# Last eight lead units on two banks in turn, and two down products ahead of the last lead product

## The chip, the cores and the metric

The kernel runs on the 8 cores of one Trainium2 chip. Each core computes one half (256 tokens) of one of the 4 batches and there is no traffic between the cores. A time is device microseconds of the slowest core, from the start to the end of one execution. The engines of a core are named as in the profile: PE (TensorE), DVE (VectorE), ACT (ScalarE), POOL (GpSimd), SP (SyncE, which issues the transfers).

## The reference

A state-space layer (Mamba) over the context, gated by the normed input, and then a mixture of eight experts with a shared one:

```
u = silu(conv(in_proj(ctx)) + conv_b)
delta = softplus(dt_proj(x_proj(u)[:16]) + b);  B, C = rest of x_proj(u)
state = state * exp(delta * A) + delta * u * B        # over 512 tokens
y = (state . C + D * u) * silu(layernorm(x))
x = x + tanh(g0) * y
x = x + tanh(g1) * moe(layernorm(x))                  # gelu(x wd + bd) * share, times wu, top 2 of 8, plus shared
```

All of it is float32. A core with the second half of the tokens needs the state at token 256. It isn't scanned: it is a sum over the first 256 tokens of exp(A * sum of later deltas) * delta * u * B. These are the "leads".

## The kernel before

The 512 channels are 4 chunks c of 128. **Leads**: 32 units, in the order chunk, group g of 4 states, half t of the 256 lead tokens (`LEADS`). For unit i, PE makes the exponent with one 128x512 product (`arg(i)`, L1202) into a PSUM bank, ACT takes its exp in place (`exp_unit(i)`, L797), DVE multiplies it by delta * u into an SBUF ring of six (`multiply_unit(i)`, L961), and PE sums two units over the tokens (`sum_lead(s)`, L1218, needs multiplies up to 2s + 1). Units rotate over three banks, `LEAD_BANKS = (5, 6, 7)`, so arg i waits for multiply i - 3. After the last sum of a chunk ACT evacuates the sums (L789), PE picks the states out (`pick_states(c)`, L1231), DVE makes the start states h0 (`start_states(c)`, L970, "start c" below), and POOL adds them to the first column of the states ("inject c", L685).

**Scans**: 16 blocks of states, 4 to a chunk, each in two halves h = 0 to 31. POOL makes dt * u * B (`outer`, L668), ACT the decays (two exps of 128x255 to a half, L818) into banks 1 to 3, DVE scans a half (L981), and POOL (blocks 5, 8 and 15: DVE) multiplies by C (`weigh`, L692). PE folds the four blocks of a chunk ("skip c", L1250, and then "fold c", L1260), and DVE gates the result into x2 ("gate c", two steps, L997 and L1001).

**Experts**: `down(e, c)` (L1315) is the product of expert e's down weights and chunk c of x2, accumulated over the chunks. With `DOWN_BANKS = (5, 5, 6, 6, 7, 7, 0, 0, 3)`, experts 4 and 5 share bank 7, 0 and 1 bank 5, 2 and 3 bank 6. The first product into a lead bank waits for the last multiply that reads it, and each waits for its chunk of x2. After the last x2 come the norm, gelu and the up products (L1368).

Each engine works through its own queue in a fixed order, written out by hand in `order_on_pe`, `order_on_act`, `order_on_dve` and `order_on_pool`. On DVE around the change the order is: multiply 24, scan 14, multiply 25, start 2, scan 15, multiply 26, scan 16, multiply 27, scan 17, multiply 28, scan 18, multiply 29, gate 0, scan 19, multiply 30, scan 20, multiply 31, scan 21, gate 1, scan 22, start 3, scan 23, scan 24. On ACT, exp k + 3 stands at the place of multiply k, and the decays of half h + 3 behind scan h, so behind exp 31 come the decays of halves 21, 22 (with a small exp of 128x16 ahead of it, L803) and 23, and then the evacuation of the last lead sum. The ordering on PE between lead 26 and fold 1 is in the rows of the section on the change.

Of the kernel before, what the change touches and what calls it, by code (L numbers as in the profile page):

```python
# [11 lines left out]
P = 128  # L12
# [22 lines left out]
LEADS = [(c, g, t) for c in range(NW) for g in range(GROUPS) for t in range(TT)]  # L35
# [30 lines left out]
DU_ON_PE = {2: 3, 3: 5}  # L66
DU_ON_ACT = {2: 4, 3: 7}
SUMS_FIRST = True
DOWN_BEFORE_FOLD = 5
DOWN_BEFORE_STATES = 6  # L70
ROWS_FROM = 22
# [42 lines left out]
def order_on_act():  # L114
# [15 lines left out]
    for what, k in order_on_dve():  # L130
        if what == "multiply":
# [6 lines left out]
            if k == DU_ON_ACT[3]:  # L138
                yield "du", 3
            if k % UNITS == UNITS - 1 and k < len(LEADS) - 1 and SUMS_FIRST:  # L140
                yield "sums", k // UNITS
            if k + EXPS_AHEAD < len(LEADS):
                yield "exp", k + EXPS_AHEAD
            if k % UNITS == UNITS - 1 and k < len(LEADS) - 1 and not SUMS_FIRST:
                yield "sums", k // UNITS
# [57 lines left out]
def order_on_pe():  # L203
    pairs = len(LEADS) // 2
    per_chunk = UNITS // 2
    yield "arg", 0
    yield "du", 0
    yield "arg", 1
    yield "arg", 2
    yield "du", 1  # L210
    yield "arg", 3
    yield "sum", 0
    for m in range(2, pairs):
        if m == DU_ON_PE[3]:
            yield "du", 3
        yield "arg", 2 * m
        if m == DU_ON_PE[2]:
            yield "du", 2
        if (m - 2) % per_chunk == per_chunk - 1:
            yield "pick", (m - 2) // per_chunk  # L220
        yield "arg", 2 * m + 1
        yield "sum", m - 1
        if m == FOLD_FIRST_AT:
            yield "skip", 0
            yield "fold", 0
    yield from (("down", (e, 0)) for e in (4, 5, 0, 1))
    yield "sum", pairs - 1
    yield "skip", 1
    yield "fold", 1
    yield "pick", NW - 1  # L230
    yield from (("down", (e, 0)) for e in (2, 3))
    yield from (("down", (e, 0)) for e in (6, 7))
    yield "tokens", 0
    yield "squares", 0
    yield from (("down", (e, 1)) for e in range(0, DOWN_BEFORE_FOLD))
    yield "skip", 2
    yield "fold", 2
    yield from (("down", (e, 1)) for e in range(DOWN_BEFORE_FOLD, 8))
    yield "tokens", 1
    yield "squares", 1  # L240
    yield "skip", NW - 1
    yield from (("down", (e, 2)) for e in range(0, DOWN_BEFORE_STATES))
    yield "tokens", 2
    yield "squares", 2
    yield "fold", NW - 1
    yield "turn", 0
    yield "turn", 1
    yield "turn", 2
    yield "tokens", 3
    yield from (("down", (e, 2)) for e in range(DOWN_BEFORE_STATES, 6))  # L250
    yield "squares", 3
    yield from (("down", (e, 2)) for e in range(6, 8))
    yield from (("down", (e, 3)) for e in range(0, 1))
    yield "spread", 0
    yield "turn", 3
    yield from (("down", (e, 3)) for e in range(1, 3))
    yield "spread", 1
    yield from (("down", (e, 3)) for e in range(3, 8))
    yield from (("down", (NX, c)) for c in range(0, NW))
# [5 lines left out]
DT_BANKS = IN_BANKS  # L265
DUT_BANK = 4
LEAD_BANKS = (5, 6, 7)
DECAY_BANKS = (1, 2, 3)
TWO_FROM = 24
LEAD_SUM_BANK = 0  # L270
# [3 lines left out]
DOWN_BANKS = (5, 5, 6, 6, 7, 7, 0, 0, 3)  # L274
# [22 lines left out]
def conv_steps(c, d):  # L297

    return sum(e < TAPS - 1 for _, e in CONV_ORDER[:CONV_ORDER.index((c, d)) + 1])


def decay_before(h):

    return h - (len(DECAY_BANKS) if h < TWO_FROM + 2 else 2)


def halves_weighed(h):

    return sum(i // HALVES in WEIGHED_ON_DVE for i in range(h))
# [7 lines left out]
def mamba_moe_kernel(nc, xz, xT, ctxT, per_partition, in_wT, dt_wT, dt_b, down_w, down_rows, up_w, up_b, out):  # L317
    bc_dram = nc.dram_tensor("bc_scratch", (2 * NS, HALF), F32, kind="Internal").ap()

    with ExitStack() as ctx:  # L320
# [3 lines left out]
        def sem(name):  # L324
            return ctx.enter_context(nc.semaphore(name))

        ps = ctx.enter_context(nc.psum_tensor("ps", [P, 8, BANK], F32))
# [69 lines left out]
        def decay_bank(h):  # L397
            return ps[:, DECAY_BANKS[h % len(DECAY_BANKS) if h < TWO_FROM else (h - TWO_FROM) % 2], :]

# [104 lines left out]
        lead_ready = sem("lead_ready")  # L504
# [210 lines left out]
        def _(act):  # L715
# [77 lines left out]
            def exp_unit(i):  # L793

                act.wait_ge(arg_done, i + 1)
                bank = ps[:, LEAD_BANKS[i % len(LEAD_BANKS)], :]
                nc.scalar.activation(bank, bank, ACT.Exp).then_inc(lead_exp, 1)  # L797

            def exp_first(c):
# [5 lines left out]
            def exp_decay(i):  # L805
# [5 lines left out]
                if k == 0:  # L811
                    if h < len(DECAY_BANKS):
                        act.wait_ge(decay_cleared, h + 1)
                    elif decay_before(h) // HALVES in WEIGHED_ON_DVE:
                        act.wait_ge(decay_cleared, len(DECAY_BANKS) + halves_weighed(decay_before(h) + 1))
                    else:
# [72 lines left out]
        def _(dve):  # L889
# [11 lines left out]
            for c, d in CONV_ORDER:  # L901
                if d == 1:
                    dve.wait_ge(u_begun, c + 1)
                else:
                    dve.wait_ge(conv_step, conv_steps(c, d - 1))
                ins = nc.vector.scalar_tensor_tensor(u[:, c, d:], ps[:, IN_BANKS[c], 0:L - d], conv_taps[:, c, TAPS - 1 - d:TAPS - d],  # L906
                                                     u[:, c, d:], ALU.mult, ALU.add)
                ins.then_inc(u_summed if d == TAPS - 1 else conv_step, 1)
# [39 lines left out]
            def clear_decay(h):  # L948

                if h < len(DECAY_BANKS):  # L950
                    dve.wait_ge(delta_kept, DT_BANKS.index(DECAY_BANKS[h]) + 1)
                    dve.wait_ge(du_ready, DT_BANKS.index(DECAY_BANKS[h]) + 1)
                nc.vector.memset(decay_bank(h).rearrange("p (s l) -> p s l", l=HALF)[:, :, 0:1], 0.0).then_inc(decay_cleared, 1)

            def multiply_unit(i):
                c, g, t = LEADS[i]
                dve.wait_ge(lead_exp, i + 1)
                dve.wait_ge(dut_ready, c + 1)
                if i >= LEAD_RING:
                    dve.wait_ge(lead_summed, (i - LEAD_RING) // TT + 1)  # L960
                nc.vector.tensor_tensor(lead[:, i % LEAD_RING].rearrange("p (n e) -> p n e", e=P),  # L961
                                        ps[:, LEAD_BANKS[i % len(LEAD_BANKS)], :].rearrange("p (n e) -> p n e", e=P),
                                        du_t[:, t, None, c * P:(c + 1) * P].broadcast_to([P, GROUP, P]),
                                        ALU.mult).then_inc(lead_ready, 1)
            def start_states(c):
# [157 lines left out]
            for t in range(TT):  # L1123
                for e in range(NE):
                    n = NE * t + e
# [8 lines left out]
        def _(pe):  # L1134
# [53 lines left out]
            def arg(i):  # L1188

                c, g, t = LEADS[i]  # L1190
                pe.wait_ge(suffix_ready, c + 1)
                pe.wait_ge(diag_a_ready, c + 1)
                bank = LEAD_BANKS[i % len(LEAD_BANKS)]
                if i >= len(LEAD_BANKS):
                    pe.wait_ge(lead_ready, i - len(LEAD_BANKS) + 1)
                elif bank == BT_BANK:
                    pe.wait_ge(bt_ready, TT)
                elif bank == MEAN_BANK:
                    pe.wait_ge(mean_kept, 1)
                elif bank == STAT_BANK:  # L1200
                    pe.wait_ge(means_ready, 1)
                nc.tensor.matmul(ps[:, bank, :], suffix[:, c, t * P:(t + 1) * P],  # L1202
                                 diag_a[:, c, g * GROUP:(g + 1) * GROUP, :].rearrange("p n e -> p (n e)"),
                                 start=True, stop=True).then_inc(arg_done, 1)
# [99 lines left out]
            def down(e, c):  # L1304
                pe.wait_ge(down_loaded, DMA * N_DOWN)
                pe.wait_ge(x2_ready, c + 1)
                if c == 0:
                    if DOWN_BANKS[e] == PICK_BANKS[-1]:
                        pe.wait_ge(h0_ready, NW)
                    if DOWN_BANKS[e] in LEAD_BANKS:  # L1310
                        pe.wait_ge(lead_ready, max(i for i in range(len(LEADS)) if LEAD_BANKS[i % len(LEAD_BANKS)] == DOWN_BANKS[e]) + 1)
                    if DOWN_BANKS[e] == TOKEN_BANK:
                        pe.wait_ge(norm_step, NORM_MEAN)
                at = e % 2 * HALF if e < NX else 0
                last = nc.tensor.matmul(ps[:, DOWN_BANKS[e], at:at + HALF], w_down[:, c, e, :], x2[:, c, :],  # L1315
                                        start=c == 0 and (e == NX or e % 2 == 0), stop=c == NW - 1 and (e == NX or e % 2 == 1))
                if c == NW - 1:
                    last.then_inc(down_done, 1)
# [26 lines left out]
            for t in range(TT):  # L1345
                tile = slice(t * P, (t + 1) * P)
                for e in range(NE):
                    n = NE * t + e
                    bank = UP_BANKS[n % len(UP_BANKS)]
# [94 lines left out]
```

## Time and profile before

| | |
|---|---|
| median of 3 runs | 139.27 us (139.04 to 151.02) |
| the profiled execution: time | 139.23 us |
| its span, slowest core (6) | 137.5 us (cores: 136.4 to 137.5) |
| PE busy | 118.4 us (86%) |
| DVE busy | 112.7 us (82%) |
| POOL busy | 100.4 us (73%) |
| ACT busy | 84.4 us (61%) |
| granted TensorE clock | 1.00 on core 6, 0.996 to 1.000 over all |

The span runs from the first to the last instruction of a core; 139.23 us is the device time of the same execution. A busy time includes matmuls that overlap their neighbours slightly. A timeline row gives the start, the length from the first instruction's start to the last one's end, and in brackets how long the engine was idle before it and what ended that. An f32 product is two passes on PE, so an arg is "x2", two downs are "x4" and four picks are "x8".

### The profile page before, as it was taken

Reading aid. Unit: us, or ns where it says so; the run is one execution under the profiler, and the core shown is the slowest. Engines: PE = TensorE matmul, PEld = TensorE weight load, DVE = VectorE, ACT = ScalarE, POOL = GpSimd, SP = SyncE. Lnnn points to the kernel's source line nnn. Section 1 sums busy time; section 2 is a strip of 40 time slices with the busy share of each in tenths; the row PEclk is TensorE's granted clock in tenths of the full one; section 3 lists DMA queues with packets and bytes.
Section 4 is the critical chain, followed back from the end, with each engine's and each line's share of the span. In section 5 each row is a group of like instructions: output and inputs, shape, how many; then the busy total and the mean of one; then the engine's idle time right before and its main releaser. Section 6 shows DMA issues by size and latency. Waiting matters only on the chain.

```text
span 137.5 us, 2218 instructions; the slowest of 8 cores (136.4 to 137.5 us)
## 1 busy us (share of the span) xinstructions
PE 118.4 (86%) x724; PEld 64.0 (47%) x724; DVE 112.7 (82%) x190; ACT 84.4 (61%) x177; POOL 100.4 (73%) x81
## 2 busy tenths in 40 slices
PE   6979977879998988885679976989699999999990
PEld 6624604434435322531144424568498688444430
DVE  6008993799999999999999999389895389989872
ACT  3119549996686679999794595548995154531000
POOL 5699986709995999799999999999993028720000
PEclk9999999999999999999999999999999999999999
DMA  3999700478959244499931197000000000000202
GB/s 111 202 260 319 296 5 10 153 105 208 333 142 324 79 83 76 88 293 266 307 66 53 57 324 307 5 0 0 0 5 0 0 2 0 0 5 0 76 0 76
DMA packets 5775, 15.94 MB, mean 116 GB/s; under 512 B 586, under 2 KB 1386, under 8 KB 5124
## 3 DMA queue, kind: packets, MB, share of 16 engines
q1 hardware_dynamic: 5764, 15.80, 39.6%
q8 instruction: 6, 0.10, 0.3%
q14 instruction: 5, 0.04, 0.1%
HBM read 11.05 MB, written 0.56 MB: 84 GB/s over the span
## 4 chain that ended last, share of the span: by engine, by line
PE 33%; POOL 27%; DVE 20%; issue 8%; DMA 4%; ACT 4%; SPq 1%; DVEq 0%; POOLq 0%
POOL states L692 12%; PE ps L1368 11%; PE ps L1315 7%; POOL diag_a L668 7%; DVE u L906 6%; POOL states L668 6%; DMA states<-in_ctxT 4%; PE ps L1202 4%; DVE states L981 4%; DVE lead L961 3%; PE ps L1260 3%; DVE z L931 2%; POOL z_gate L645 2%; PE ps L1371 1%; PE ps L1218 1%
## 5 line engine op out<-in xcount | busy, mean ns | idle before, releaser
L1202 PE MATMUL ps<-diag_a,suffix 128*128 128x512 f32 x64 | 33.9, 626 | 3.0 <-DVE lead L961 2.1
L668 POOL TENSOR_TENSOR states<-dd_own,b_own 128x1024 f32<-128x1024 f32 x12 | 28.1, 2362 | 4.3 <-DMA dd_own<-dd 4.3
L818 ACT ACTIVATE ps<-dd_own,per_p 128x255 f32<-128x255 f32 x64 | 28.0, 469 | 4.1 <-DVE states L981 3.6
L797 ACT ACTIVATE ps<-ps 128x512 f32<-128x512 f32 x32 | 18.7, 585 | 10.9 <-PE ps L1202 10.9
L981 DVE TENSOR_TENSOR_SCAN states<-ps,states 128x512 f32<-128x512 f32 x20 | 24.2, 1210 | 0.0
L692 POOL TENSOR_TENSOR states<-states,c_own 128x1024 f32<-128x1024 f32 x10 | 23.6, 2380 | 0.0
L961 DVE TENSOR_TENSOR lead<-ps,du_t 128x512 f32<-128x512 f32 x32 | 21.5, 673 | 0.3 <-ACT ps L797 0.2
L1315 PE MATMUL ps<-x,w_down 128*128 128x256 f32 x72 | 17.8, 387 | 1.4 <-DVE lead L961 0.7
L1202 PEld LDWEIGHTS ps<-diag_a,suffix 128*128 128x128 f32 x64 | 10.0, 189 | 12.9 <-issue 11.9
L1368 PE MATMUL ps<-w_up,diag_a 128*128 128x512 f32 x36 | 15.9, 592 | 0.0
L1315 PEld LDWEIGHTS ps<-x,w_down 128*128 128x128 f32 x72 | 13.0, 190 | 4.2 <-issue 2.8
L648 POOL TENSOR_TENSOR diag_a<-ident,per_p 128x2048 f32<-128x2048 f32 x4 | 14.3, 3608 | 0.6 <-ACT per_p L720 0.6
L1218 PE MATMUL ps<-lead,b_t 128*32 128x128 f32 x256 | 10.3, 278 | 4.8 <-DVE lead L961 4.8
L1218 PEld LDWEIGHTS ps<-lead,b_t 128*32 128x32 f32 x256 | 6.0, 108 | 17.1 <-DVE lead L961 14.1
L1130 DVE SCALAR_TENSOR_TENSOR z<-ps,gated_share,z 128x512 f32<-128x512 f32 x16 | 12.0, 750 | 1.5
L906 DVE SCALAR_TENSOR_TENSOR u<-ps,per_p,u 128x511 f32<-128x511 f32 (+2 forms) x12 | 8.2, 744 | 5.7 <-ACT u L724 5.6
L1368 PEld LDWEIGHTS ps<-w_up,diag_a 128*128 128x128 f32 x36 | 6.8, 190 | 7.7 <-issue 5.7
L668 POOL TENSOR_TENSOR diag_a<-dd_own,b_own 128x1024 f32<-128x1024 f32 x4 | 9.5, 2386 | 0.0
L712 POOL TENSOR_TENSOR diag_a<-diag_a,dd 128x256 f32<-128x256 f32 x9 | 6.3, 729 | 3.9 <-ACT dd L874 2.3
L1148 PE MATMUL ps<-states 128*128 128x512 f32 x16 | 7.5, 615 | 1.0 <-DMA states<-in_ctxT 1.0
L981 DVE TENSOR_TENSOR_SCAN diag_a<-ps,diag_a 128x512 f32<-128x512 f32 x6 | 7.2, 1220 | 0.9 <-ACT ps L818 0.6
L692 POOL TENSOR_TENSOR diag_a<-diag_a,c_own 128x1024 f32<-128x1024 f32 x3 | 7.1, 2417 | 0.0
(141 smaller groups left out, 176.4 us busy)
## 6 DMA issues: line engine op xcount, KB each, us to landing
dd_own<-dd SPq DMA_DIRECT2D x16, 256.0 KB, 4.8
w_down<-in_down_w SPq DMA_DIRECT2D x2, 1152.0 KB, 10.6
states<-in_down_rows SPq DMA_DIRECT2D x1, 2048.0 KB, 9.3
w_up<-in_up_w SPq DMA_DIRECT2D x1, 1280.0 KB
z<-in_xz SPq DMA_DIRECT2D x1, 1024.0 KB, 10.5
w_up<-in_up_w SPq DMA_DIRECT2D x1, 1024.0 KB
states<-in_in_wT SPq DMA_DIRECT2D x2, 256.0 KB, 3.7
states<-in_ctxT SPq DMA_DIRECT2D x2, 256.0 KB, 4.7
```

Of the source, the lines that this page charges most:

```text
L648: nc.gpsimd.tensor_tensor(diag_a[:, c], ident[:, None, :].broadcast_to([P, NS, P]), a_neg[:, c, :, None].broadcast_to([P, NS, P]), ALU.mul ...
L668: nc.gpsimd.tensor_tensor(block_states(j).rearrange("p (s l) -> p s l", l=HALF), dd_own[:, j % DD_RING, 1, None, :].broadcast_to([P, OWN, ...
L692: nc.gpsimd.tensor_tensor(block_states(j), block_states(j), c_own[:], ALU.mult).then_inc(weighed_pool, 1)
L797: nc.scalar.activation(bank, bank, ACT.Exp).then_inc(lead_exp, 1)
L818: nc.scalar.activation(decay_bank(h)[:, k * HALF + 1:(k + 1) * HALF], dd_own[:, j % DD_RING, 0, 1:HALF], ACT.Exp, scale=a_own[:, j, s:s + ...
L906: ins = nc.vector.scalar_tensor_tensor(u[:, c, d:], ps[:, IN_BANKS[c], 0:L - d], conv_taps[:, c, TAPS - 1 - d:TAPS - d], u[:, c, d:], ALU. ...
L961: nc.vector.tensor_tensor(lead[:, i % LEAD_RING].rearrange("p (n e) -> p n e", e=P), ps[:, LEAD_BANKS[i % len(LEAD_BANKS)], :].rearrange(" ...
L981: nc.vector.tensor_tensor_scan(to, decay_bank(h), half_states(h), 0.0, ALU.mult, ALU.add).then_inc(scanned, 1)
L1202: nc.tensor.matmul(ps[:, bank, :], suffix[:, c, t * P:(t + 1) * P], diag_a[:, c, g * GROUP:(g + 1) * GROUP, :].rearrange("p n e -> p (n e) ...
L1218: last = nc.tensor.matmul(ps[n * BLOCK:(n + 1) * BLOCK, LEAD_SUM_BANK, g * P:(g + 1) * P], b_t[:, t, g * GROUP + n:g * GROUP + n + 1].broa ...
L1315: last = nc.tensor.matmul(ps[:, DOWN_BANKS[e], at:at + HALF], w_down[:, c, e, :], x2[:, c, :], start=c == 0 and (e == NX or e % 2 == 0), s ...
L1368: last = nc.tensor.matmul(o, h[:, e, tile], w_up[:, e, :], start=True, stop=e < NX)
```

## The change

Leads 24 to 31 use banks 5 and 6 in turn. Leads 24 and 25 fall on banks 5 and 6, as before. From 26 on, arg i waits for multiply i - 2. Bank 7 is last used by lead 23, so `down(4, 0)` and `down(5, 0)` can be issued ahead of arg 31, and no longer stand between sum 14 and sum 15.

```diff
+EARLY_DOWN_AT, EARLY_DOWN = 15, (4, 5)
+DOWN_BEFORE_LAST_SUM = (0, 1)
...
+        if m == EARLY_DOWN_AT:
+            yield from (("down", (e, 0)) for e in EARLY_DOWN)
         yield "arg", 2 * m + 1
         yield "sum", m - 1
...
-    yield from (("down", (e, 0)) for e in (4, 5, 0, 1))
+    yield from (("down", (e, 0)) for e in DOWN_BEFORE_LAST_SUM)
     yield "sum", pairs - 1
...
 LEAD_BANKS = (5, 6, 7)
+TWO_LEADS_FROM = 24
...
+def lead_bank(i):
+
+    if i < TWO_LEADS_FROM:
+        return LEAD_BANKS[i % len(LEAD_BANKS)]
+    return LEAD_BANKS[(i - TWO_LEADS_FROM) % 2]
+
+
+def lead_before(i):
+
+    return max((k for k in range(i) if lead_bank(k) == lead_bank(i)), default=None)
+
+
+def last_lead(bank):
+
+    return max(k for k in range(len(LEADS)) if lead_bank(k) == bank)
...
-                bank = LEAD_BANKS[i % len(LEAD_BANKS)]
-                if i >= len(LEAD_BANKS):
-                    pe.wait_ge(lead_ready, i - len(LEAD_BANKS) + 1)
+                bank = lead_bank(i)
+                if lead_before(i) is not None:
+                    pe.wait_ge(lead_ready, lead_before(i) + 1)
...
-                        pe.wait_ge(lead_ready, max(i for i in range(len(LEADS)) if LEAD_BANKS[i % len(LEAD_BANKS)] == DOWN_BANKS[e]) + 1)
+                        pe.wait_ge(lead_ready, last_lead(DOWN_BANKS[e]) + 1)
```

PE's queue at the end of the leads, in the kernel before (arg 28 and 29, sum 13, arg 30 and 31, sum 14, down 4, 5, 0 and 1, sum 15, skip 1):

```order
L1202 MATMUL ps<-diag_a,suffix 128x512 x2
L1218 MATMUL ps<-lead,b_t 32x128 x8
L1202 MATMUL ps<-diag_a,suffix 128x512 x2
L1218 MATMUL ps<-lead,b_t 32x128 x8
L1315 MATMUL ps<-x,w_down 128x256 x4
L1218 MATMUL ps<-lead,b_t 32x128 x8
L1250 MATMUL ps<-u,diag_d 128x256
```

The same place of PE's queue in the changed kernel, with the semaphores that each waits for (22 lines further down in the file: L1224 is arg, L1240 a lead sum, L1337 a down product, L1272 skip):

```order
L1224 MATMUL ps<-diag_a,suffix 128x512 [waits lead_ready,diag_a_ready,suffix_ready]
L1337 MATMUL ps<-x,w_down 128x256 [waits lead_ready,x2_ready,down_loaded] x2
L1224 MATMUL ps<-diag_a,suffix 128x512 [waits lead_ready,diag_a_ready,suffix_ready]
L1240 MATMUL ps<-lead,b_t 32x128 [waits lead_ready]
L1240 MATMUL ps<-lead,b_t 32x128 x7
L1337 MATMUL ps<-x,w_down 128x256 [waits lead_ready,x2_ready,down_loaded] x2
L1240 MATMUL ps<-lead,b_t 32x128 [waits lead_ready]
L1240 MATMUL ps<-lead,b_t 32x128 x7
L1272 MATMUL ps<-u,diag_d 128x256 [waits h0_ready,x2_ready]
```

Arg 30 and arg 31 now stand apart with down 4 and 5 between them, and only down 0 and 1 stay between sum 14 and sum 15.

PE's queue in the changed kernel at arg 26 (arg 26, pick 2, arg 27, sum 12, skip 0):

```order
L1224 MATMUL ps<-diag_a,suffix 128x512 [waits lead_ready,diag_a_ready,suffix_ready]
L1253 MATMUL ps<-pick,lead_sum 128x4 [waits h0_ready,lead_sum_ready]
L1253 MATMUL ps<-pick,lead_sum 128x4 x3
L1224 MATMUL ps<-diag_a,suffix 128x512 [waits lead_ready,diag_a_ready,suffix_ready]
L1240 MATMUL ps<-lead,b_t 32x128 [waits lead_sum_ready,lead_ready]
L1240 MATMUL ps<-lead,b_t 32x128 x7
L1272 MATMUL ps<-u,diag_d 128x256 [waits h0_ready,diag_d_ready]
```

Here no row has moved: the kernel before has the same rows in this order. Only the value of `lead_ready` for which the two args wait is one higher (multiply 24 and 25 instead of 23 and 24).

## Rows read from the trace of the kernel before

**Rows 1.** Page, part 4: share of the span by engine in the chain that ended last

```profile
PE 33%; POOL 27%; DVE 20%; issue 8%; DMA 4%; ACT 4%; SPq 1%; DVEq 0%; POOLq 0%
```

**Rows 2.** The same chain in order of time: start us, us, what

```profile
85.56 4.65 POOL diag_a L668 x2
...
92.44 0.27 POOL diag_a L685
92.71 4.64 POOL states L692 x2
```

**Rows 3.** Timeline of PE, 66 to 98 us

```profile
69.78 1.13 PE L1202 MATMUL ps<-diag_a,suffix 128*128 128x512 f32 x2
71.17 1.05 PE L1231 MATMUL ps<-pick,lead_sum 128*128 128x4 f32 x8 [0.26 <-ACT lead_sum L789]
72.08 1.10 PE L1202 MATMUL ps<-diag_a,suffix 128*128 128x512 f32 x2
...
79.97 1.10 PE L1202 MATMUL ps<-diag_a,suffix 128*128 128x512 f32 x2 [0.17 <-DVE lead L961]
...
82.49 1.10 PE L1315 MATMUL ps<-x,w_down 128*128 128x256 f32 x4 [0.26 <-issue]
84.25 1.10 PE L1315 MATMUL ps<-x,w_down 128*128 128x256 f32 x4 [0.66 <-DVE lead L961]
85.88 0.64 PE L1218 MATMUL ps<-lead,b_t 128*32 128x128 f32 x16 [0.52 <-DVE lead L961]
...
88.94 1.05 PE L1231 MATMUL ps<-pick,lead_sum 128*128 128x4 f32 x8
...
97.49 0.85 PE L1260 MATMUL ps<-states,fold 128*32 128x256 f32 x12 [1.11 <-POOL states L692]
```

**Rows 4.** Timeline of DVE, 66 to 98 us

```profile
70.20 0.67 DVE L961 TENSOR_TENSOR lead<-ps,du_t 128x512 f32<-128x512 f32 x1
...
72.50 0.23 DVE L970 SCALAR_TENSOR_TENSOR h<-ps,per_p,first 128x16 f32<-128x16 f32 x1
72.64 1.21 DVE L981 TENSOR_TENSOR_SCAN states<-ps,states 128x512 f32<-128x512 f32 x1
73.77 0.67 DVE L961 TENSOR_TENSOR lead<-ps,du_t 128x512 f32<-128x512 f32 x1
...
79.13 0.69 DVE L961 TENSOR_TENSOR lead<-ps,du_t 128x512 f32<-128x512 f32 x1
...
81.97 0.42 DVE L1001 TENSOR_TENSOR x<-x,ps 128x256 f32<-128x256 f32 x1
...
85.15 0.67 DVE L961 TENSOR_TENSOR lead<-ps,du_t 128x512 f32<-128x512 f32 x1
85.74 1.21 DVE L981 TENSOR_TENSOR_SCAN states<-ps,states 128x512 f32<-128x512 f32 x1
89.08 0.49 DVE L997 SCALAR_TENSOR_TENSOR ps<-ps,per_p,z_gate 128x256 f32<-128x256 f32 x1 [2.13 <-PE ps L1260]
...
91.08 0.21 DVE L970 SCALAR_TENSOR_TENSOR h<-ps,per_p,first 128x16 f32<-128x16 f32 x1
...
92.74 3.52 DVE L981 TENSOR_TENSOR_SCAN diag_a<-ps,diag_a 128x512 f32<-128x512 f32 x3 [0.33 <-POOL diag_a L685]
```

**Rows 5.** Timeline of ACT, 66 to 98 us

```profile
77.35 0.58 ACT L797 ACTIVATE ps<-ps 128x512 f32<-128x512 f32 x1 [2.76 <-PE ps L1202]
...
81.66 0.88 ACT L818 ACTIVATE ps<-dd_own,per_p 128x255 f32<-128x255 f32 x2
...
86.58 1.15 ACT L789 ACTIVATE lead_sum<-ps 128x512 f32<-128x512 f32 x1 [0.44 <-PE ps L1218]
```

**Rows 6.** Timelines of DVE and PE, 90 to 112 us: gate 2, skip 3

```profile
100.91 0.42 DVE L1001 TENSOR_TENSOR x<-x,ps 128x256 f32<-128x256 f32 x1
...
101.56 0.68 PE L1250 MATMUL ps<-u,diag_d 128*128 128x256 f32 x2
```

**Rows 7.** Busy time by stretch: us, then PE, PEld, DVE, ACT, POOL busy, PEclk, DMA share, GB/s

```profile
70.00:82.00 12.00, 11.04 (x102) 4.90 (x101) 11.73 (x19) 8.40 (x19) 12.00 (x7) 1.00 0.41 119
```

More of the change, by code:

```diff
@@ L795, in exp_unit @@
                 act.wait_ge(arg_done, i + 1)
-                bank = ps[:, LEAD_BANKS[i % len(LEAD_BANKS)], :]
+                bank = ps[:, lead_bank(i), :]
                 nc.scalar.activation(bank, bank, ACT.Exp).then_inc(lead_exp, 1)
@@ L961, in multiply_unit @@
                 nc.vector.tensor_tensor(lead[:, i % LEAD_RING].rearrange("p (n e) -> p n e", e=P),
-                                        ps[:, LEAD_BANKS[i % len(LEAD_BANKS)], :].rearrange("p (n e) -> p n e", e=P),
+                                        ps[:, lead_bank(i), :].rearrange("p (n e) -> p n e", e=P),
                                         du_t[:, t, None, c * P:(c + 1) * P].broadcast_to([P, GROUP, P]),
```

## Prediction

> **What bounds the kernel now.** I read the shares of the chain that ended last first: TensorE (PE) carries 33% of the span, GpSimd (POOL) 27%, VectorE (DVE) 20% [rows 1]. That is an average over stages, so I read the same chain in order of time around the edit [rows 2]. It runs on POOL from before 85.56 us to 97.35 us, an unbroken row of outer products and weighings (0.27 us of it is the injection at 92.44), and passes to PE at 97.49 us with fold 2 [rows 3]. From there PE hardly rests, so what delays PE after 97.49 delays the end. In the stretch that the edit touches, 69 to 91 us, three other engines run beside POOL: PE [rows 3], DVE [rows 4] and ScalarE (ACT) [rows 5]. DVE is the busy one until 86.9 us, with a scan and a multiply in turn. PE waits for it in places: sum 15 starts at 85.88, right after the last multiply ends (85.15 + 0.67 = 85.82).
>
> Two slacks decide the case. Start 3 on DVE ends at 91.08 + 0.21 = 91.29, and the injection that needs it starts at 92.44 because POOL is busy: about 1.0 us to spare [rows 2, 4]. PE sat idle 1.11 us before fold 2, waiting for POOL [rows 3]. So lateness of pick 3 under 1 us is not lost through POOL.
>
> **Part 1: down 4 and 5 go ahead of arg 31.** The work is the same: 4 passes, 1.10 us [rows 3]. Nothing is removed, only moved on one queue. Can an earlier start be worth something? Before, these products start at 82.49, right behind gate 0 (81.97 + 0.42 = 82.39) [rows 4], not behind a bank. They need x2 of chunk 0, so no free bank brings them forward. And what follows, sum 15, is held by multiply 31 and not by them: PE idles 0.66 and 0.52 us ahead of down 0 and sum 15 [rows 3]. The gain is zero. The cost is that arg 31, which before started at 79.97, now stands behind two products that wait for gate 0.
>
> **Part 2: two banks for leads 24 to 31.** Units 24 and 25 still take banks last used three leads ago. Arg 26 to 31 wait for the multiply two units back. One round trip is: multiply end to arg 0.15 us (79.13 + 0.69 = 79.82 to 79.97), arg 1.10, then exp 0.56 to 0.58, with under 0.1 us between engines: about 1.9 us [rows 3 to 5]. DVE leaves scan, multiply, scan between them, at steps of some 1.13 + 0.58 + 1.13 = 2.8 us of starts (a scan's and a multiply's start steps in the multiply-scan alternation; DVE's rows overlap a little). So steady rotation fits. What doesn't fit is where something else is queued between:
>
> - *Arg 26.* It started at 69.78; now it needs multiply 24, which ends at 70.20 + 0.67 = 70.87, so 71.02: 1.24 late. Pick 2 behind it moves from 71.17 to about 72.07 (+0.90, as 0.26 us of its old wait for the lead sum is absorbed) and ends 72.07 + 1.05 = 73.12. Start 2 on DVE stood at 72.50 and now starts at about 73.19: **DVE is 0.69 late**, all it queues with it [rows 3, 4].
> - *Arg 27, sum 12, fold 0, arg 28* go 0.90 late on PE (72.08 becomes 72.98) [rows 3]. Exp 28, for which ACT waited 2.76 us, starts at 77.35 + 0.90 = 78.25 [rows 5]; DVE wants it at multiply 28, 79.13 + 0.69 = 79.82. Fits.
> - *Arg 30* waits for multiply 28 (79.82 + 0.69 = 80.51), starts at 80.66, done 81.76; its exp ends near 82.4 and is wanted after 84. Fits.
> - *Down 4, 5, arg 31.* Gate 0 ends at 82.39 + 0.69 = 83.08. Downs 83.18, arg 31 about 0.92 us later, 84.10 to 85.20; exp 31 85.27 to 85.83. DVE wants multiply 31 at 85.15 + 0.69 = 85.84. It meets within a tenth: multiply 31 at about 85.90, ends 86.57 (+0.75) [rows 3 to 5]. Had multiply 31 been ready 0.5 us sooner, this would be the stall.
> - *What is queued behind exp 31 on ACT*: the decays of halves 21, 22 and 23, then the evacuation of the last lead sum. Decay 21 followed exp 31 at 81.66, now at 85.75, and 0.87 us long ends 86.62, just after scan 21 is due (0.2 us of slip, not queued ahead of the multiply). The three pairs and a small exp take about 2.6 us, so the evacuation starts at 88.3 instead of 86.58 and ends at 89.45 [rows 5].
>
> Meanwhile PE: arg 31 to 85.15, sum 14 (0.57), down 0 and 1 (0.92) to 86.65, where multiply 31 has just ended: sum 15 at 86.65 instead of 85.88, **+0.77**. Skip 1 and fold 1 follow, pick 3 at 88.94 + 0.77 = 89.71 [rows 3], 0.26 after the evacuation. Gate 1 and start 3 on DVE move by the same (89.08 to 89.85, start 3 end 91.29 to 92.06) [rows 4].
>
> Where the 0.77 goes: POOL's injection has 1.0 us to spare, so POOL isn't late. PE's 1.11 us before fold 2 hides it there. But DVE goes on from start 3 through scan 23 to scan 24, which stood at 92.74 after an idle of 0.33 us (and 0.08 us of overlap in the rows) [rows 4]: scans 24 to 31 are 0.77 - 0.41 = 0.36 late. They lead to gate 2, whose second step stood at 100.91 + 0.42 = 101.33; skip 3 on PE needs it and stood at 101.56 [rows 6]. With 0.1 us between the engines that leaves 0.13 us. So skip 3, and with it the end, is 0.36 - 0.13 = 0.23 late.
>
> **Sum**: 0 (downs) + 0.77 (late at start 3) - 0.41 (idle before scan 24) - 0.13 (slack at skip 3) = +0.23 us. Against the profiled execution's own 139.23 us (span 137.5) that is 139.5. The median of the runs shown is 139.27, practically the same. In short: end shift is the lateness s of start 3, less 0.54, not below zero; beyond s = 1.0 POOL is late too, by less than that. Bounds of s: 0.4, if DVE takes up start 2 faster than I work out, to 1.5, if the downs and the decays each cost half a microsecond more. I take 0.77, as each link has a row behind it. The ends give 139.2 and 140.2.
>
> A rule that speaks against the change: PE's granted clock is 1.00 from 70 to 82 us, the level of 2.4 GHz, with nearly 1 us of idle spread over the stretch [rows 7]. The Trainium skill (TensorE: Matmul & The Clock Gate, "A second HAM failure mode: psum-queue depth-cycling") says that cycling through PSUM banks each iteration can leave PE idle so often between groups that its clock swings to the low level. By that rule the matmuls after the stalls would run at half speed; by the row, nothing changes.
>
> **The rivals.**
> (a) *Fully hidden*, s under 0.54: no change, 139.2. For it: DVE's 0.69 is the most certain part, and alone gives 0.15. Against: the link down, arg 31, exp 31 meets multiply 31 with no room. Chance 0.25.
> (b) *Forecast*, +0.05 to +0.6, about 139.5. Chance 0.45.
> (c) *Slower, but within 2%*: the exp 31 chain is longer than I have it, multiply 31 and the evacuation behind the decays slip by another 0.4 to 1.5 us, s is 1.1 to 2.2: +0.6 to +1.7, 139.8 to 140.9. For it: three decay pairs stand behind exp 31 on one queue. Chance 0.22.
> (d) *The other side: slower by over 2%*. One mechanism: the rotation of two banks does not fit between the multiplies, so each of arg 26 to 31 costs DVE a wait of its own. It decides from s = 2.8 + 0.54 = 3.3 us, that is 0.55 for each of six units: the round trip would have to be about 3.35 us against the slot of 2.8, and not 1.9. Then 142.1 or more. Against it: the arithmetic above. Chance 0.03.
> (e) *The clock*: PE falls from 2.4 to 1.2 GHz after its new gaps. PE is busy 11.04 of 12 us from 70 to 82 [rows 7]; twice that time for even a third of it adds 3.7 us, less the slack. About 142.5. Chance 0.01, as the gaps of now never brought it. By the rule of the Trainium skill named above this is what would happen.
> (f) *Faster*: DVE, less late than worked out, and PE's early downs take idle out of 82 to 86 us. PE's idle there is 0.66 + 0.52 us [rows 3], but it ends with multiply 31, so at most 0.2 us reach sum 15: 139.0. Chance 0.04; over 2% faster needs 2.8 us, which no wait here holds: 0.01 at most.
>
> **The numbers.** Likeliest 139.5. Range 139.0 to 140.4: it takes in (a), (b), (f) and the near half of (c), some 0.85 in all. Changes of about 2% are what a measurement can tell from none: same 0.95, slower 0.04, faster 0.01.
>
> **What would show it.** In the profile after: arg 26 about 1.2 us later; start 2 about 0.7 late behind pick 2; down 4 and 5 right behind gate 0, then arg 31, exp 31, multiply 31 with less than 0.2 us of wait on DVE; the last lead sum's evacuation behind three pairs of decays; start 3 some 0.8 late; POOL's injection at its old time; PE's idle before fold 2 shrunk from 1.1 to about 0.3; skip 3 waiting for gate 2. If multiply 31 waits over 0.5 us, or the injection of chunk 3 waits for start 3, the forecast is wrong towards (c) or (d).

## The result and the profile after

The changed kernel takes 140.84 us (median of 5 executions) against 139.27 us before. The ratio is 1.0125, with a 95% interval of 1.0086 to 1.0164: slower, by less than 2%, and by more than the range allowed (139.0 to 140.4). One of the five took 153.48 us with two cores at a clock of 0.81 and 0.83, a slow state that the kernel before falls into too (151.02 us), and the ratios and counts below leave such executions out.

| | before | after |
|---|---|---|
| the profiled execution: time | 139.23 us | 140.52 us |
| its span, slowest core (6) | 137.5 us | 138.8 us |
| spans of the cores | 136.4 to 137.5 | 136.9 to 138.8 |
| mean granted clock of the cores | 0.996 to 1.000 | 0.987 to 1.000 |
| PE busy, core 6 | 118.4 us | 120.2 us |

The instructions are the same 2218, yet PE is 1.8 us busier. The cores differ, which queues alone would not explain. This is the view of the cores (us from first to last instruction, mean granted clock) of the changed kernel:

```profile
core 0: 138.6 us, clock 0.988
core 1: 136.9 us, clock 0.998
core 2: 137.5 us, clock 1.000
core 3: 138.6 us, clock 0.988
core 4: 137.0 us, clock 1.000
core 5: 137.7 us, clock 0.987
core 6: 138.8 us, clock 0.988
core 7: 137.3 us, clock 1.000
```

Four cores have a clock below 0.99. Three of them are the longest, at 138.6 to 138.8 us, and core 5 with 137.7 is just above the longest of the rest. The cores at 0.998 and above take 136.9 to 137.5 us, as before. Busy time by stretch of core 6 (columns as in [rows 7]) finds the place:

```profile
70.00:82.00 12.00, 9.50 (x84) 4.47 (x84) 11.41 (x18) 6.89 (x15) 12.00 (x7) 1.00 0.46 126
82.00:90.00 8.00, 7.29 (x64) 4.26 (x68) 5.34 (x7) 4.44 (x11) 8.00 (x6) 0.79 0.43 144
```

PE is busy 9.50 us from 70 to 82 us where it was 11.04 [rows 7], still at 1.00, and from 82 to 90 us its granted clock is 0.79 on average. In that second stretch the clock fell from 2.4 to 1.2 GHz for a while.

PE's timeline of core 6, the same stretch (compare [rows 3]; L1224 is arg, L1240 a lead sum, L1253 pick, L1337 a down product, L1282 fold):

```profile
70.78 1.10 PE L1224 MATMUL ps<-diag_a,suffix 128*128 128x512 f32 x2 [1.16 <-DVE lead L983]
71.71 0.95 PE L1253 MATMUL ps<-pick,lead_sum 128*128 128x4 f32 x8
...
80.19 1.10 PE L1224 MATMUL ps<-diag_a,suffix 128*128 128x512 f32 x2 [1.01 <-DVE lead L983]
82.71 2.05 PE L1337 MATMUL ps<-x,w_down 128*128 128x256 f32 x4 [1.43 <-issue]
84.55 1.65 PE L1224 MATMUL ps<-diag_a,suffix 128*128 128x512 f32 x2
...
98.33 1.93 PE L1282 MATMUL ps<-states,fold 128*32 128x256 f32 x32
```

Down 4 and 5 take 2.05 us, not 1.10, and arg 31 behind them 1.65 instead of 1.10. Ahead stand two idle times with only arg 30 between, 1.01 and 1.43 us. Core 1 in the same execution, the same two groups:

```profile
82.32 1.10 PE L1337 MATMUL ps<-x,w_down 128*128 128x256 f32 x4 [1.43 <-issue]
83.26 1.02 PE L1224 MATMUL ps<-diag_a,suffix 128*128 128x512 f32 x2
```

It has the same 1.43 us of idle, the same 1.16 and 1.01 us ahead of arg 26 and 30, and the same 9.50 us of busy PE from 70 to 82 us, and its clock stayed at 1.00 from 62 to 98 us (0.998 over its span): down 4 and 5 take 1.10 us. So two cores with the same order of work and the same idle can differ.

Idle was not new to this place. In the kernel before, arg 25 and the lead sum between it and arg 26 already waited:

```profile
67.59 1.10 PE L1202 MATMUL ps<-diag_a,suffix 128*128 128x512 f32 x2 [1.09 <-DVE lead L961]
69.21 0.64 PE L1218 MATMUL ps<-lead,b_t 128*32 128x128 f32 x16 [0.52 <-DVE lead L961]
```

These 1.09 and 0.52 us are there in both kernels. The change puts 1.16 us right behind them.

What follows on DVE of core 6 (compare [rows 4]; L983 multiply, L1003 scan, L1019 gate, L992 start):

```profile
72.70 0.23 DVE L992 SCALAR_TENSOR_TENSOR h<-ps,per_p,first 128x16 f32<-128x16 f32 x1 [0.36 <-PE ps L1253]
...
86.86 0.69 DVE L983 TENSOR_TENSOR lead<-ps,du_t 128x512 f32<-128x512 f32 x1 [1.40 <-ACT ps L819]
87.71 1.22 DVE L1003 TENSOR_TENSOR_SCAN states<-ps,states 128x512 f32<-128x512 f32 x1 [0.16 <-ACT ps L840]
90.98 0.49 DVE L1019 SCALAR_TENSOR_TENSOR ps<-ps,per_p,z_gate 128x256 f32<-128x256 f32 x1 [2.05 <-PE ps L1282]
...
92.97 0.21 DVE L992 SCALAR_TENSOR_TENSOR h<-ps,per_p,first 128x16 f32<-128x16 f32 x1
```

Multiply 31 waits 1.40 us for exp 31. Start 3 comes late enough for POOL to wait for it, which it didn't before, and skip 3 on PE waits for gate 2:

```profile
93.32 0.23 POOL L707 TENSOR_TENSOR diag_a<-diag_a,h 128x16 f32<-128x16 f32 x1 [1.06 <-DVE h L992]
...
102.84 0.70 PE L1272 MATMUL ps<-u,diag_d 128*128 128x256 f32 x2 [0.30 <-DVE x L1023]
```

To compare executions whose starts differ by some tenths, I measure from the start of multiply 24 (the last one that the change can't touch; 70.20 in [rows 4], 69.97 after) to the start of the last product of the program on PE (133.21 before, 134.51 after, core 6). On core 6 that is 63.01 us before and 64.54 after, **+1.53**. On core 1, with its clock full, it is 62.98 before and 63.00 after: **+0.02**. Cores 0 and 3, which fell in the same place, have 64.41 and 64.54. Core 5 fell earlier (0.79 from 70 to 78 us, behind the idle ahead of arg 26) and has 63.84, so a fall there is cheaper.

### The profile page after: what moved, and what is told of

The parts are those of the page before. It is cut to its first block, busy times and chain, and to the rows that moved or that the text cites. A ratio compares the mean times of both kernels' runs of the same rounds, so it can differ in the third digit from the quotient of the medians.

```text
span 138.8 us, 2218 instructions; the slowest of 8 cores (136.9 to 138.8 us)
## 1 busy us (share of the span) xinstructions
PE 120.2 (87%) x724; PEld 65.4 (47%) x724; DVE 112.9 (81%) x190; ACT 84.3 (61%) x177; POOL 100.5 (72%) x81
## 4 chain that ended last, share of the span: by engine, by line
PE 48%; DVE 29%; issue 11%; ACT 9%; DVEq 1%
PE ps L1390 11%; PE ps L1224 9%; PE ps L1337 9%; DVE lead L983 6%; DVE u L928 6%; DVE states L1003 6%; PE ps L1282 4%; PE ps L1170 3%; PE ps L1240 3%; ACT ps L840 3%; PE ps L1162 3%; DVE z L953 2%; ACT states L847 2%; DVE ps L1003 2%; PE ps L1272 1%
## 5 line engine op out<-in xcount | busy, mean ns | idle before, releaser
L1224 PE MATMUL ps<-diag_a,suffix 128*128 128x512 f32 x64 | 34.4, 635 | 5.0 <-DVE lead L983 4.0
L1003 DVE TENSOR_TENSOR_SCAN states<-ps,states 128x512 f32<-128x512 f32 x20 | 24.2, 1210 | 0.2 <-ACT ps L840 0.2
L983 DVE TENSOR_TENSOR lead<-ps,du_t 128x512 f32<-128x512 f32 x32 | 21.5, 673 | 1.7 <-ACT ps L819 1.6
L1337 PE MATMUL ps<-x,w_down 128*128 128x256 f32 x72 | 18.7, 402 | 1.9 <-issue 1.4
L1224 PEld LDWEIGHTS ps<-diag_a,suffix 128*128 128x128 f32 x64 | 10.4, 193 | 14.5 <-issue 13.3
L1337 PEld LDWEIGHTS ps<-x,w_down 128*128 128x128 f32 x72 | 13.5, 198 | 5.2 <-issue 3.7
L1240 PEld LDWEIGHTS ps<-lead,b_t 128*32 128x32 f32 x256 | 6.0, 108 | 16.4 <-DVE lead L983 11.4
L1240 PE MATMUL ps<-lead,b_t 128*32 128x128 f32 x256 | 10.3, 278 | 3.8 <-DVE lead L983 3.8
L1170 PE MATMUL ps<-states 128*128 128x512 f32 x16 | 8.3, 676 | 0.0
L1003 DVE TENSOR_TENSOR_SCAN diag_a<-ps,diag_a 128x512 f32<-128x512 f32 x6 | 7.2, 1214 | 0.6 <-ACT ps L840 0.6
```

The lines of the kernel that those rows point to most:

```text
L1003: nc.vector.tensor_tensor_scan(to, decay_bank(h), half_states(h), 0.0, ALU.mult, ALU.add).then_inc(scanned, 1)
L1240: last = nc.tensor.matmul(ps[n * BLOCK:(n + 1) * BLOCK, LEAD_SUM_BANK, g * P:(g + 1) * P], b_t[:, t, g * GROUP + n:g * GROUP + n + 1].broa ...
```

## The experiments

Two theories. **Clock**: the 1.5 us are the price of the lower granted clock, which the new idle of PE brings. **Queue**: arg 31, behind two products that wait for gate 0, makes multiply 31 late, and the clock only goes along. All eight kernels ran beside the kernel before, on the same chip: its own median was 139.65 us beside e1 to e4 and 139.69 beside e5 to e8. The chip was not the same for the two sets.

### e1: PE's idle filled

```diff
+        if m == EARLY_DOWN_AT:
+            yield "fill", 4
         yield "arg", 2 * m
...
         if m == EARLY_DOWN_AT:
+            yield "fill", 5
             yield from (("down", (e, 0)) for e in EARLY_DOWN)
...
+            def fill(n):
+                for _ in range(n):
+                    nc.tensor.matmul(ps[:, FILL_BANK, 0:P], ones[:, 0:P], ones[:, 0:P], start=True, stop=True)
```

> The changed kernel with nine products of ones (128x128, two passes each) put into PE's idle: four ahead of arg 30, five ahead of down 4 and 5, into bank 7, whose contents are not used then. Nothing that the output needs is moved. Clock theory: what cost 1.5 us is the lower granted clock from 82 to 90 us on four cores, which came behind PE's idle of 1.01 and 1.43 us. With the idle filled the clock stays at 1.00 on each core, down 4 and 5 take 1.10 us and not 2.05, and the time is 139.2 to 139.6. Queue theory (the rival): arg 31 behind two products that wait for gate 0 is what makes multiply 31 late, and the clock only goes along with it. Then the fillers change nothing or cost, 140.6 to 141.2.

Measured: 140.02 us, ratio 1.0012 (0.9986 to 1.0038). PE's timeline of the profiled core (L1348 is the filler, L1228 arg, L1341 down):

```profile
79.55 1.16 PE L1348 MATMUL ps<-ones 128*128 128x128 f32 x8
80.63 1.10 PE L1228 MATMUL ps<-diag_a,suffix 128*128 128x512 f32 x2
81.56 1.28 PE L1348 MATMUL ps<-ones 128*128 128x128 f32 x10
83.15 1.10 PE L1341 MATMUL ps<-x,w_down 128*128 128x256 f32 x4 [0.31 <-issue]
84.09 1.02 PE L1228 MATMUL ps<-diag_a,suffix 128*128 128x512 f32 x2
```

The queue is that of the changed kernel with nine products more, and most of the loss is gone. That speaks against the queue theory, which gave 140.6 to 141.2. The median lies 0.4 us above the clock theory's 139.2 to 139.6, because some executions still had cores at 0.985 to 0.987 (table below). Where those come from is the question of e6.

### e2, e3, e4: the halves, and the downs one place later

e2, two banks only:

```diff
-EARLY_DOWN_AT, EARLY_DOWN = 15, (4, 5)
-DOWN_BEFORE_LAST_SUM = (0, 1)
+EARLY_DOWN_AT, EARLY_DOWN = 15, ()
+DOWN_BEFORE_LAST_SUM = (4, 5, 0, 1)
```

> Only the first half of the change: two banks from lead 24, down 4 and 5 back between sum 14 and sum 15. PE's idle ahead of arg 30 stays at 1.0 us, that ahead of the downs goes. Clock theory: if both idle times together bring the clock down, it stays at 1.00 here and the time is 139.2 to 139.6; if the bank rotation alone is enough, some cores show under 0.99 and 140 to 140.8. Queue theory: arg 31 is no longer behind the downs, 139.2 to 139.6 whatever the clock does. In both, start 2 is 0.4 late and start 3 0.4 to 0.6.

e3, early downs only:

```diff
-TWO_LEADS_FROM = 24
+TWO_LEADS_FROM = 32
```

> Only the second half: three banks as before, down 4 and 5 ahead of arg 31 (bank 7 is then read last by multiply 29, which is done when gate 0 is). Arg 26 to 30 come at their old times, so arg 30 ends near 79.8 and PE sits idle about 2.7 us until gate 0. Clock theory: so long an idle brings the clock down on as many cores or more, and the time is 140.3 to 141.3. Queue theory: DVE isn't late from start 2, so exp 31 is ready some 0.1 us ahead of multiply 31 if the clock is full; the time is 139.2 to 139.5.

e4, the downs behind arg 31:

```diff
-        if m == EARLY_DOWN_AT:
-            yield from (("down", (e, 0)) for e in EARLY_DOWN)
         yield "arg", 2 * m + 1
+        if m == EARLY_DOWN_AT:
+            yield from (("down", (e, 0)) for e in EARLY_DOWN)
```

> The changed kernel with down 4 and 5 one place later, behind arg 31 and ahead of sum 14. Arg 31 then waits for multiply 29 alone (idle some 0.7 us after 1.0 us ahead of arg 30), and the downs fill PE behind it. Clock theory: less idle in one piece, the clock stays at 1.00 on most cores, 139.2 to 139.7. Queue theory: multiply 31 is on time, 139.2 to 139.5. The run tells the two apart only if the clock falls: then it is 140 or more by the clock theory.

Measured: e2 140.06 us, 1.0011 (0.9980 to 1.0041). e3 141.1 us, 1.0102 (1.0051 to 1.0153). e4 139.94 us, 1.0012 (0.9984 to 1.0040). So the early downs carry most of the loss, alone about as much as with the two banks. e4's median is 0.24 us over the range that the clock theory gave it and 0.44 over that of the queue theory. It has cores with a low clock (table below), and doesn't tell the theories apart. e3 tells the theories apart. Its core 2 kept its clock, its core 3 did not. First core 2, then core 3, PE from arg 30 on:

```profile
78.57 1.12 PE L1224 MATMUL ps<-diag_a,suffix 128*128 128x512 f32 x2
82.40 1.10 PE L1337 MATMUL ps<-x,w_down 128*128 128x256 f32 x4 [2.70 <-DVE x L1023]
83.34 1.02 PE L1224 MATMUL ps<-diag_a,suffix 128*128 128x512 f32 x2
84.29 0.64 PE L1240 MATMUL ps<-lead,b_t 128*32 128x128 f32 x16
```

```profile
79.30 1.12 PE L1224 MATMUL ps<-diag_a,suffix 128*128 128x512 f32 x2
83.13 2.04 PE L1337 MATMUL ps<-x,w_down 128*128 128x256 f32 x4 [2.71 <-DVE x L1023]
84.97 1.91 PE L1224 MATMUL ps<-diag_a,suffix 128*128 128x512 f32 x2
86.81 1.08 PE L1240 MATMUL ps<-lead,b_t 128*32 128x128 f32 x16
87.82 1.78 PE L1337 MATMUL ps<-x,w_down 128*128 128x256 f32 x4
```

The same queue, the same 2.7 us of idle. On core 2 the distance from multiply 24 to the last product is 133.10 - 70.10 = 63.00, as before the change. On core 3 it is 136.27 - 70.83 = 65.44, 2.4 us more. The queue theory has no place for this difference, and its 139.2 to 139.5 for e3 is missed by 1.6 us. e2 in its profile had a fall too, 0.79 from 70 to 78 us on two cores, behind the idle ahead of arg 26 that two banks bring. Its core 5:

```profile
71.18 1.10 PE L1224 MATMUL ps<-diag_a,suffix 128*128 128x512 f32 x2 [1.16 <-DVE lead L983]
72.11 0.95 PE L1253 MATMUL ps<-pick,lead_sum 128*128 128x4 f32 x8
72.92 2.03 PE L1224 MATMUL ps<-diag_a,suffix 128*128 128x512 f32 x2
```

Arg 26 and pick 2 still ran at the full clock, and arg 27 behind them took 2.03 us. From multiply 24 to the last product core 5 has 134.10 - 70.37 = 63.73, 0.7 us more than a core that kept its clock. So the bank rotation alone is not free either, only its falls are rarer and cheaper. For e2 the branch of the clock theory came true in which the rotation alone is enough (some cores under 0.99, 140 to 140.8). The queue theory's 139.2 to 139.6, whatever the clock does, was missed.

### e5: e3 with its idle filled

```diff
         if m == EARLY_DOWN_AT:
+            yield "fill", 9
             yield from (("down", (e, 0)) for e in EARLY_DOWN)
...
+            def fill(n):
+                pe.wait_ge(lead_ready, 29)
+                for _ in range(n):
+                    nc.tensor.matmul(ps[:, FILL_BANK, 0:P], ones[:, 0:P], ones[:, 0:P], start=True, stop=True)
```

> The kernel of e3 (three banks, down 4 and 5 ahead of arg 31) with nine products of ones in PE's idle ahead of the two downs, into bank 6, which arg 31 overwrites. Clock theory: the 2.7 us of idle shrink to about 0.4, the clock stays at 1.00 on every core in this stretch, down 4 and 5 take 1.10 us, and the time falls from 141.1 to 139.3 to 139.8. Queue theory: the queue is that of e3, so the time stays at 140.6 to 141.4.

Measured: 139.60 us, ratio 0.9987 (0.9950 to 1.0024), from e3's 1.0102. PE of the profiled core (L1347 the filler, L1339 down):

```profile
80.23 2.27 PE L1347 MATMUL ps<-ones 128*128 128x128 f32 x18
82.85 1.10 PE L1339 MATMUL ps<-x,w_down 128*128 128x256 f32 x4 [0.34 <-issue]
```

Products that nothing needs, put into the idle, take the whole loss away: the 2.7 us of idle are 0.34, and no core record is at 0.99 or below.

### e6: e1 with the idle ahead of arg 26 filled too

```diff
+FILL_AHEAD = {13: 4, 15: 4}
...
-        if m == EARLY_DOWN_AT:
-            yield "fill", 4
+        if m in FILL_AHEAD:
+            yield "fill", FILL_AHEAD[m]
```

> The kernel of e1 with four more products of ones ahead of arg 26, where PE idled 1.16 us. e1 still had single cores at 0.985 to 0.987 in some executions. Clock theory: those come from a fall behind the idle ahead of arg 26; with it filled too, hardly any core shows 0.988 or less over its span, and the median comes down from 140.0 to about that of the kernel before, within 0.2 us. Rival: the cores at 0.986 come from elsewhere and the median stays near 140.0.

Measured: 139.65 us, ratio 1.0000 (0.9970 to 1.0030). The cores near 0.986 are gone, so those that e1 still had came from the idle ahead of arg 26. e1, e2 and e4 have this idle in common, and nearly the same count of such cores: 11, 12 and 11 of 88 (table below).

The profiled execution of e6 took 141.01 us with a clock of 1.00 on its longest core (139.3 us). This core reached multiply 24 only at 71.97 us, where the others did at 69.88 to 70.40, and took the same 63.00 us from there. Such executions occur in the kernel before too (up to 141.27 us, with no core below 0.995 in those above 141 us). In the one that was traced the delay comes ahead of the change. What makes it is open.

### e8: the idle alone

The kernel before, with one wait more and no instruction moved:

```diff
                 bank = LEAD_BANKS[i % len(LEAD_BANKS)]
+                if i == len(LEADS) - 1:
+                    pe.wait_ge(x2_ready, 1)
                 if i >= len(LEAD_BANKS):
```

> The kernel before, all in its old order, but arg 31 also waits for gate 0, so PE idles some 2.6 us ahead of it and nothing is put between arg 30 and arg 31. At full clock arg 31 would end at 83.6 and exp 31 at 84.2, well ahead of multiply 31 (85.15). Clock theory: the idle brings the clock down on most cores, arg 31, sum 14, down 4 and 5 run at half speed there, part of it is lost before sum 15: 139.6 to 140.6, with cores at 0.988. Queue theory: no queue was changed, 139.3 to 139.6.

Measured: 141.75 us, ratio 1.0119 (1.0082 to 1.0155), more than the clock theory's 140.6 at most. The profiled core, 5 (L1204 arg, L1220 a lead sum, L1317 down; four downs in the x8):

```profile
84.52 1.10 PE L1204 MATMUL ps<-diag_a,suffix 128*128 128x512 f32 x2 [2.86 <-DVE x L1001]
85.55 0.74 PE L1220 MATMUL ps<-lead,b_t 128*32 128x128 f32 x16
86.22 3.54 PE L1317 MATMUL ps<-x,w_down 128*128 128x256 f32 x8
89.69 0.64 PE L1220 MATMUL ps<-lead,b_t 128*32 128x128 f32 x16
```

Here multiply 31 was not late (87.03, with no idle ahead of it on DVE), but the four downs took 3.54 us. Core 2, with its clock full, had the same idle:

```profile
82.60 1.10 PE L1204 MATMUL ps<-diag_a,suffix 128*128 128x512 f32 x2 [2.85 <-DVE x L1001]
83.63 0.64 PE L1220 MATMUL ps<-lead,b_t 128*32 128x128 f32 x16
84.20 1.99 PE L1317 MATMUL ps<-x,w_down 128*128 128x256 f32 x8
```

The low clock hit the products ahead of sum 15 and pushed sum 15 itself. So the fall costs whatever stands on the path when it comes. The forecast fell short because on some cores the low clock came at once and lasted longer. On core 3 arg 31 already took 2.04 us, and from multiply 24 to the last product it has 135.67 - 69.99 = 65.68. Its mean clock is 0.975, as in 12 of the 57 low records.

Per kernel: how many core records have a mean clock of 0.99 or below, and the median span of those and of the others.

| kernel | records | at 0.99 or below | span of those | span of the others |
|---|---|---|---|---|
| before (beside e5 to e8) | 264 | 0 | | 137.5 us |
| after | 32 | 14 | 138.6 us | 137.05 us |
| e3, early downs only | 40 | 28 | 138.55 us | 137.25 us |
| e8, idle only | 88 | 57 | 138.8 us | 137.3 us |
| e2, two banks only | 88 | 12 | 138.25 us | 137.3 us |
| e4, downs behind arg 31 | 88 | 11 | 138.2 us | 137.5 us |
| e1, two idle times filled | 88 | 11 | 138.3 us | 137.5 us |
| e5, e3 filled | 80 | 0 | | 137.45 us |
| e6, all three filled | 96 | 0 | | 137.5 us |

Each of the four such executions of the changed kernel had at least one core below 0.99, and the time is that of the slowest core. By the medians a core that keeps its clock takes what it took before (137.05 to 137.5 us). In e1, four of eleven executions had no such core; their median is 139.6 us.

### e7: a version to beat both

From the kernel before:

```diff
-GATE_AT = {18: 0, 21: 1, 29: 2}
+GATE_AT = {18: 0, 21: 1, 28: 2}
...
-DOWN_BEFORE_FOLD = 5
-DOWN_BEFORE_STATES = 6
+DOWN_BEFORE_FOLD = 7
+DOWN_BEFORE_STATES = 8
...
-    yield from (("down", (e, 2)) for e in range(DOWN_BEFORE_STATES, 6))
     yield "squares", 3
-    yield from (("down", (e, 2)) for e in range(6, 8))
-    yield from (("down", (e, 3)) for e in range(0, 1))
+    yield from (("down", (e, 3)) for e in range(0, 3))
     yield "spread", 0
     yield "turn", 3
-    yield from (("down", (e, 3)) for e in range(1, 3))
+    yield from (("down", (e, 3)) for e in range(3, 5))
     yield "spread", 1
-    yield from (("down", (e, 3)) for e in range(3, 8))
+    yield from (("down", (e, 3)) for e in range(5, 8))
```

(The square of chunk 2 on ACT moves up by one scan as well.)

> A version meant to beat both, from the kernel before: down 5 and 6 of chunk 1 into PE's 1.1 us of idle ahead of fold 2, gate 2 on DVE one scan earlier (behind scan 28), down 6 and 7 of chunk 2 ahead of fold 3, and as many products of chunk 3 in their place. Skip 3 should start at about 100.6 instead of 101.56 and fold 3 at 105.4 instead of 105.54 with two more products done. Theory of the chain (PE bounds the end from fold 2 on, and waits there for POOL and gate 2): 0.8 to 1.0 us less than the kernel before. Rival: fold 3 is held by DVE's last weighing, which gate 2 delays, or the downs' order brings a wait elsewhere; then 0 to 0.3 us.

Measured: 138.93 us, ratio 0.9939 (0.9915 to 0.9963). PE's timeline (L1258 fold, L1313 down, L1248 skip):

```profile
97.33 1.93 PE L1258 MATMUL ps<-states,fold 128*32 128x256 f32 x32 [0.25 <-POOL states L690]
...
100.55 0.68 PE L1248 MATMUL ps<-u,diag_d 128*128 128x256 f32 x2
101.06 3.62 PE L1313 MATMUL ps<-x,w_down 128*128 128x256 f32 x16
```

The idle ahead of fold 2 shrinks from 1.11 [rows 3] to 0.25 us, and skip 3 starts 30.50 us after multiply 24 (at 70.05) where it took 31.36 (101.56 - 70.20) [rows 4, 6]. From multiply 24 to the last product is 132.26 - 70.05 = 62.21 us against 63.01: 0.80 less, the near end of the 0.8 to 1.0 expected from the chain (the medians differ by 0.76). It beats the kernel before by 0.6%, and, by the two ratios, the changed one by 1.8%. No core record at 0.99 or below occurred.

## Why the prediction was wrong

The failing step is the clock: rival (e), given 0.01 with the words "the gaps of now never brought it", and no term for it in the sum. What the runs showed in its place is a clock that fell on 14 of 32 core records, at 1.53 us on the slowest core. The argument from the row was weak. [rows 7] shows the clock while PE is busy 11.04 of 12 us, and the change itself makes this row untrue: it became 9.50 of 12. (That figure alone doesn't decide either: core 1 had the same 9.50 and kept its clock.) The forecast worked out each new wait of PE (arg 26 1.24 us late, arg 30 at 80.66, the downs at 83.18) and used them only as lateness. It never looked at them as idle in one piece: 1.16 us ahead of arg 26, 1.01 ahead of arg 30, 1.43 ahead of down 4, where the waits between 69.78 us and sum 15 had been 0.17 to 0.66 us each [rows 3].

The rule of the Trainium skill (TensorE: Matmul & The Clock Gate, "A second HAM failure mode: psum-queue depth-cycling"), that idle of PE between groups of matmuls that cycle through PSUM banks can make the clock swing to its low level, was weighed and put aside. The trace agrees that such idle can bring the low level (0.79 from 82 to 90 us), and e5 and e6 show that the loss goes with the idle. The change of the bank rotation isn't needed for it: e3 and e8 keep the three banks of the kernel before, and their cores fell most often.

The price in (e) was wrong too: it doubled a third of PE's busy time in 12 us, which gives 3.7 us. What ran at the low clock was down 4, 5 and arg 31, (2.05 - 1.10) + (1.65 - 1.10) = 1.5 us.

The two signs that the forecast had named for (c) or (d) both came on core 6: multiply 31 waited 1.40 us, and the injection of chunk 3 waited 1.06 us for start 3. They didn't tell (e) from (c).

The other steps, each from the start of multiply 24. The measure is core 1, where the clock stayed; where core 6 is named, it had not yet fallen or the fall is the point:

- **Down 4 and 5 are worth nothing earlier**: right. They stand right behind gate 0 (82.32), and sum 15 gained nothing.
- **Arg 26 1.24 late, start 2 0.69 late**: arg 26 comes at 70.78 - 69.97 = 0.81 us behind multiply 24's start, 0.01 from the 0.82 worked out (core 6; core 1 has the same 0.81). Start 2 is 0.43 late (72.70 - 69.97 = 2.73 against 2.30; 2.73 on core 1 too). The term is oversized by 0.26 us: pick 2 began 0.93 us behind arg 26's start and not 1.05, and lasted 0.95, not 1.05.
- **Exp 31 meets multiply 31 within a tenth**: on core 1 multiply 31 had no wait, and was 0.46 late, nearly all of it from start 2. "Had multiply 31 been ready 0.5 us sooner, this would be the stall" became true on the cores whose exp 31 was 1.5 us later: 1.40 us of wait.
- **s of 0.77**: 0.58 on core 1 (21.47 against 20.89 us from multiply 24 to start 3), most of the difference being the oversized term of start 2, and 2.12 on core 6 (23.00 against 20.88).
- **End shift is s less 0.54**: fits at both ends. Core 1: 0.58 - 0.54 = 0.04, measured 0.02. Core 6: 2.12 - 0.54 = 1.58, measured 1.53. Also that POOL is late too once s is over 1.0: its injection waited 1.06 us, with skip 3 the tighter link (it waited 0.30 for gate 2).

So on a core with a full clock it was nearly rival (a), hidden. Case (c) has this size, and the range reached only its near part; but (c) put it down to decays queued behind exp 31, and that queue was only the place where the loss passed through.

## What to carry to other kernels

When a change makes PE wait longer, look at each piece of its idle as well as at the lateness: here three new pieces of 1.0 to 1.4 us, hidden from the critical chain at full clock, brought 1.5 us through a lower clock. Look at every core: the time is that of the slowest of eight, so what strikes one core in eight decides most executions (in e1 seven of eleven). And prefer to move work into idle of PE (e7: 0.6% gained) to opening new idle by a wait that comes early in an in-order queue; where such idle can't be avoided, cheap products into a free bank kept the clock here (e5, e6).

## What the runs showed of the hardware

- A fall to the lower clock followed idle pieces of 1.0 to 1.4 us with little work between them, and not on every core: 14 of 32 records (after). Where the one new piece left was the 1.16 us ahead of arg 26, behind the old 1.09 and 0.52 us, it was 11 of 88 (e1), and with it filled too none of 96 (e6). With one idle of 2.7 us it was 28 of 40 (e3), with 2.86 us 57 of 88 (e8). Why one core falls and its neighbour with the same timeline doesn't is open; no run here tells.
- The low clock could set in some products behind the idle: in e2's core 5 arg 26 and pick 2 ran at the full clock (1.10 and 0.95 us), and arg 27 took 2.03 us.
- It lasted past the idle: in e3's core 3 down, arg, sum and down again, from 83.13 to 89.6 us, ran slow. On core 6 of the changed kernel it ended within arg 31 (1.65 us and not 1.91).
- Four to nine products of ones in each idle piece were enough to keep the clock in each of 176 records of e5 and e6.
